# Expert low parts on two engines, a shorter batch norm chain between two phases, and unread matmuls there

**Profiler page.** How to read it: one execution, slowest core, us unless ns; L and a number is a source line. 1 busy time by engine, 2 the same in 40 slices (tenths; PEclk the granted TensorE clock), 3 DMA queues, 4 the chain that set the end, 5 groups by cost and what they waited for, 6 DMA issues and landing times.

```text
span 1617.6 us, 53791 instructions
## 1 busy us (share of the span) xinstructions
PE 1493.6 (92%) x16642; PEld 1273.2 (79%) x16642; DVE 1327.6 (82%) x4209; ACT 1252.3 (77%) x3633; POOL 1089.8 (67%) x1323
## 2 busy tenths in 40 slices
PE   3999999984899999999999999999999999999985
PEld 3888888874787888888888888888888888888874
DVE  5555555554898999999999999999999999999984
ACT  4555555531888899988999988899888999888974
POOL 3433334423777887787778888887777788888864
PEclk9999999996999999999999999999999999999997
DMA  5444444321787877777777777777777787767766
GB/s 182 143 143 143 136 139 137 134 90 65 138 157 151 163 158 161 163 157 166 170 169 168 160 151 156 163 157 164 159 160 165 174 167 164 161 149 161 163 107 118
DMA packets 599202, 243.98 MB, mean 151 GB/s; under 512 B 545906, under 2 KB 562290, under 8 KB 599154
## 3 DMA queue, kind: packets, MB, share of 16 engines
q1 hardware_dynamic: 599154, 243.38, 66.6%
HBM read 75.52 MB, written 33.55 MB: 67 GB/s over the span
## 4 chain that ended last, share of the span: by engine, by line
PE 32%; DVE 14%; ACT 9%; issue 8%; DMA 3%; SPq 3%; POOL 2%; DVEq 1%; ACTq 0%; POOLq 0%
PE ps_g L1110 16%; PE ps_g L1126 11%; ACT prob L917 5%; DMA pt<-prob 3%; DVE a L1006 3%; ACT prob L925 3%; SPq L775 2%; DVE nonzero L1014 2%; PE ps_s L1140 2%; POOL prob L848 2%; DVE partials L970 2%; DVE x L963 2%; DVE result L1040 1%; PE ps_o L1159 1%; ACT ot_raw L904 1%
## 5 line engine op out<-in xcount | busy, mean ns | idle before, releaser
L848 POOL TENSOR_TENSOR prob<-prob 128x512 f16<-128x512 f32 x512 | 593.1, 1171 | 199.5 <-ACT prob L925 186.4
L917 ACT ACTIVATE prob<-a,least 128x256 f32<-128x256 f32 x1024 | 509.6, 500 | 29.5 <-DVE least L1006 16.9
L1006 DVE CUSTOM_DVE_ANT_0 a<-ps_s,bias 128x256 f32<-128x256 f32 x1024 | 375.7, 418 | 19.9 <-DVE nonzero L1014 7.0
L1110 PE MATMUL ps_g<-h2t,attn_hi 128*128 128x256 f32 x2048 | 339.9, 289 | 6.7 <-DVE h2t L980 3.3
L1014 DVE TENSOR_REDUCE nonzero<-a 128x2 f32<-128x512 f32 x512 | 338.9, 678 | 2.6 <-issue 2.6
L925 ACT ACTIVATE prob<-prob 128x512 f16<-128x512 f32 x512 | 315.5, 622 | 16.5 <-DMA pt<-prob 7.4
L1110 PEld LDWEIGHTS ps_g<-h2t,attn_hi 128*128 128x128 f32 x2048 | 284.5, 191 | 16.2 <-DVE h2t L980 10.2
L1159 PE MATMUL ps_o<-pt,v 128*32 128x256 f16 x6144 | 189.1, 276 | 57.8 <-DMA pt<-prob 57.8
L1159 PEld LDWEIGHTS ps_o<-pt,v 128*32 128x32 bf16 x6144 | 158.6, 98 | 78.6 <-issue 66.5
L1110 PE MATMUL ps_g<-h2t,attn_lo 128*128 128x256 f32 x1024 | 207.5, 285 | 0.0
L917 ACT ACTIVATION_READ_ACCUMULATOR prob<-a,least 128x1 f32 x1024 | 193.6, 189 | 1.5 <-issue 1.5
(11 more groups left out here) (108 smaller groups left out, 2636.5 us busy)
## 6 DMA issues: line engine op xcount, KB each, us to landing
x_in<-in_x SPq DMA_DIRECT2D x32, 512.0 KB, 4.3
out_t_scratch<-out_t SPq DMA_DIRECT2D x32, 512.0 KB, 3.0
h<-in_x SPq DMA_DIRECT2D x32, 512.0 KB, 5.4
out_t<-out_t_scratch SPq DMA_DIRECT2D x32, 512.0 KB, 4.2
out<-result SPq DMA_DIRECT2D x64, 256.0 KB, 2.3
adj_t_in<-in_adj_t SPq DMA_DIRECT2D x32, 256.0 KB, 3.2
adj_in<-in_adj SPq DMA_DIRECT2D x32, 256.0 KB, 5.5
pt<-prob SPq DMA_TRANSPOSE x512, 3.3
```

The lines of the kernel that those rows point to most:

```text
L848: pool.tensor_tensor(prob16[:, h % 4, 1], prob[:, h % PROBS], prob16[:, h % 4, 0], ALU.subtract).then_inc(p_lo_ready, 1)
L917: op = act.activation(prob[:, h % PROBS, t], a[:, h % AS, t], ACT.Exp, bias=least[:, h % AS, t:t + 1], scale=-1.0, accum_out=row_sum[:, u, ...
L1006: op = dve.tensor_tensor_reduce(a[:, h % AS, t], ps_s[:, h % QUAD, t], bias[:, u, t], -1.0, BIG, ALU.add, ALU.min, least[:, h % AS, t:t + 1])
L1110: op = pe.matmul(ps_g[:, QK_BANK[t], w * N:(w + 1) * N], (attn_hi, attn_lo)[s][:, w * KT + k, t * P:(t + 1) * P], h2t[:, m, k], start=((s, ...
```

**Starting point.**

| what | value |
|---|---|
| time, median of 3 runs | 1619.68 us (1619.15 to 1620.67) |
| profiled execution: time / span | 1619.39 us / 1617.6 us |
| mean granted TensorE clock | 0.981 of full speed |
| busy share: TensorE / VectorE / ScalarE / GpSimd | 92% / 82% / 77% / 67% |

**Reference program.**

```python
def layer0(h, adj):                                   # mixture of 4 experts, one per graph
    top1 = argmax(h.mean(axis=1) @ router_w + router_b)
    out = einsum('bnm,bmk->bnk', adj, einsum('bnh,bhk->bnk', h, expert_w[top1]))
    # batch norm: mean and variance over all rows of all graphs of the same expert
    mean, var = segment sums of out, out*out over top1, divided by the rows of the expert
    return relu((out - mean[top1]) * rsqrt(var[top1] + 1e-5) * gamma[top1] + beta[top1])

def layer1(h, adj):                                   # 16 heads of 32, bias adj + adj
    a = q @ k.T * 512**-0.5 + 2 * adj
    a = where(any(a != 0, axis=-1), a, -inf);  p = softmax(a)
    return (p @ v) @ Wo.T

x = x + layer0(relu(layernorm(x)), adj)               # x: 32 graphs x 256 rows x 512
x = x + layer1(relu(layernorm(x)), adj)
```

**Change tried.** Three things. GpSimd computes every second block of `expert_lo`. In the batch norm chain the sums over graphs 0 to 30 are taken before the last graph's moments are awaited; `bn_apply` is computed for graphs 0 and 1 only at the end of phase one, and for the other 30 at the start of VectorE's phase two; the first graph's scale and shift is halved between GpSimd and ScalarE. TensorE gets 36 matmuls at its end of phase one, 12 at its start of phase two, and 16 ahead of the first `transpose_h2`, whose results nobody reads.

```diff
+KEEP = (36, 12, 16)
...
+        kept = out_moments[:].rearrange("p b k s -> p (b k s)")
+        def apply_bn_to(dve, bs, then):
+            count = bs.stop - bs.start
+            pv = kept[:, 0:E * KT * count].rearrange("p (b k e) -> p b k e", b=count, k=KT)
+            for s in range(2):
+                then(dve.tensor_tensor(pv, kept_onehot[:, :, bs]...to_broadcast([P, count, KT, E]),
+                                       eab[:, s]...to_broadcast([P, count, KT, E]), ALU.mult))
+                then(dve.tensor_reduce(bn_apply[:, s, bs], pv, AX_X, ALU.add))
...
+                def expert_low(e):                       # GpSimd
+                    for k in range(KT * e + 1, KT * (e + 1), 2):
+                        pool.wait_ge(expert_hi_ready, k + 1)
+                        pool.tensor_tensor(expert_lo[:, k], raw_w[:, k], expert_hi[:, k].bitcast(F32),
+                                           ALU.subtract).then_inc(expert_lo_pool, 1)
                 normaliser(0, 0)
+                expert_low(0)
                 normaliser(0, 1)
+                for e in range(1, E):
+                    expert_low(e)
                 split_adj(0, 0)
                 split_adj(0, 1)
...
                 def expert_low(e):                       # VectorE
-                    for k in range(KT * e, KT * (e + 1)):
+                    for k in range(KT * e, KT * (e + 1), 2):
...
                         if not more:
                             count_graphs()
+                            graph_sums(slice(0, B - 1), B - 1)
+                            return
                         dve.wait_ge(out_t_ready, b + 1)
...
+                def last_graph():
+                    dve.wait_ge(out_t_ready, B)
+                    for k in range(KT):
+                        op = dve.bn_stats(out_moments[:, B - 1, k], out_t[:, 1, k])
+                    op.then_inc(out_moments_ready, 1)
+                    graph_sums(slice(B - 1, B), B)
+                    expert_sums()
...
+                    then(dve.tensor_copy(kept_onehot, onehot))
+                    dve.wait_ge(bn_inv_step, 1)
...
+                    apply_bn_to(dve, slice(0, 2), then)
-                for s in range(2):
-                    pv = ...
-                    then(dve.tensor_tensor(pv, onehot...to_broadcast([P, B, KT, E]), eab[:, s]..., ALU.mult))
-                    then(dve.tensor_reduce(bn_apply[:, s], pv, AX_X, ALU.add))
...
                 pair(PAIRS - 1, True)                    # TensorE, end of phase one
+                pe.wait_ge(attn_lo_ready, PAIRS)
+                for n in range(KEEP[0]):
+                    pe.matmul(ps_support[:, 0], attn_hi[:, 0, 0:P], attn_hi[:, n % KT], start=True, stop=True)
...
-            for k in range(KT):                          # GpSimd, apply_bn
+            for k in range(HALF if isinstance(i, int) and b == 0 else KT):
                 op = pool.tensor_scalar(y[:, k], y[:, k], scale_shift[:, 0, k:k + 1], ...)
...
+        act.wait_ge(scale_shift_ready, 1)                # ScalarE, start of phase two
+        act.wait_ge(landed[0], 32)
+        for k in range(HALF, KT):
+            act.activation(y[:, k], y[:, k], ACT.Identity, bias=scale_shift[:, 1, k:k + 1],
+                           scale=scale_shift[:, 0, k:k + 1]).then_inc(first_y_ready, 1)
         frames(act, ...)
...
+        apply_bn_to(dve, slice(2, B), then)              # VectorE, start of phase two
         frames(dve, ...)
...
+        def keep_clock(count):                           # TensorE, phase two
+            for n in range(count):
+                pe.matmul(ps_s[:, QUAD - 1]..., attn_hi[:, 0, 0:P], attn_hi[:, n % KT], start=True, stop=True)
         def transpose_h2(i, u, half):
             if half == 0:
+                if isinstance(i, int) and b == 0:
+                    keep_clock(KEEP[2])
...
+        keep_clock(KEEP[1])
         frames(pe, steps_of(PE_AT), near, far)
```

More of the change, by code:

```diff
@@ L99, in build @@
         expert_hi_ready = sem("expert_hi_ready")
-        expert_lo_ready = sem("expert_lo_ready")
+        expert_lo_dve = sem("expert_lo_dve")
+        expert_lo_pool = sem("expert_lo_pool")
         pads_ready = sem("pads_ready")
@@ L153, in wait_alone @@
             eng.sem_inc(waits_passed, 1)
+        kept = out_moments[:].rearrange("p b k s -> p (b k s)")
+        kept_onehot = kept[:, 480:480 + E * B].rearrange("p (e b) -> p e b", e=E)
+        eab = kept[:, 480 + E * B:480 + E * B + 2 * E * KT].rearrange("p (s e k) -> p s e k", s=2, e=E)
+        def apply_bn_to(dve, bs, then):
+            count = bs.stop - bs.start
+            pv = kept[:, 0:E * KT * count].rearrange("p (b k e) -> p b k e", b=count, k=KT)
+            for s in range(2):
+                then(dve.tensor_tensor(pv, kept_onehot[:, :, bs].rearrange("p e b -> p b e").unsqueeze(2).to_broadcast([P, count, KT, E]),
+                                       eab[:, s].rearrange("p e k -> p k e").unsqueeze(1).to_broadcast([P, count, KT, E]), ALU.mult))
+                then(dve.tensor_reduce(bn_apply[:, s, bs], pv, AX_X, ALU.add))
         with ExitStack() as one:
@@ L198, in build @@
             einv = tmp(E, KT)
-            eab = tmp(2, E, KT)
             etmp = tmp(E, KT)
@@ L229, in _ @@
                 load_x(1, 0)
-                sp.wait_ge(expert_lo_ready, KT * E)
+                sp.wait_ge(expert_lo_dve, KT * E // 2)
+                sp.wait_ge(expert_lo_pool, KT * E // 2)
                 def pair(i, last):
@@ L440, in expert_low @@
                 def expert_low(e):
-                    for k in range(KT * e, KT * (e + 1)):
+                    for k in range(KT * e, KT * (e + 1), 2):
                         dve.wait_ge(expert_hi_ready, k + 1)
                         dve.tensor_tensor(expert_lo[:, k], raw_w[:, k], expert_hi[:, k].bitcast(F32),
-                                          ALU.subtract).then_inc(expert_lo_ready, 1)
+                                          ALU.subtract).then_inc(expert_lo_dve, 1)
                 row_moments(0, 0)
@@ L477, in pair, with graph_sums @@
                         op.then_inc(out_moments_ready, 1)
+                def graph_sums(bs, ready):
+                    dve.wait_ge(out_moments_ready, ready)
+                    m = out_moments[:, bs].rearrange("p b k s -> p s k b")
+                    half = float(N // 2)
+                    dve.tensor_tensor(gtmp[:, 0, :, bs], m[:, 1], m[:, 1], ALU.mult)
+                    dve.tensor_tensor(gtmp[:, 1, :, bs], m[:, 4], m[:, 4], ALU.mult)
+                    then(dve.tensor_tensor(gsum[:, 0, :, bs], m[:, 1], m[:, 4], ALU.add))
+                    then(dve.tensor_tensor(gtmp[:, 0, :, bs], gtmp[:, 0, :, bs], gtmp[:, 1, :, bs], ALU.add))
+                    then(dve.tensor_tensor(gsum[:, 1, :, bs], m[:, 2], m[:, 5], ALU.add))
+                    dve.tensor_scalar(gsum[:, 0, :, bs], gsum[:, 0, :, bs], half, None, ALU.mult)
+                    then(dve.scalar_tensor_tensor(out=gsum[:, 1, :, bs], in0=gtmp[:, 0, :, bs], scalar=half, in1=gsum[:, 1, :, bs],
+                                                  op0=ALU.mult, op1=ALU.add))
@@ new lines, in expert_sums @@
+                def expert_sums():
+                    mask = onehot.unsqueeze(2).to_broadcast([P, E, KT, B])
+                    for s in range(2):
+                        then(dve.tensor_tensor(pick, gsum[:, s].unsqueeze(1).to_broadcast([P, E, KT, B]), mask, ALU.mult))
+                        then(dve.tensor_reduce(esum[:, s], pick, AX_X, ALU.add))
+                def last_graph():
[5 more added lines that the diff above has]
+                    expert_sums()
+                    for s in range(2):
+                        then(dve.tensor_tensor(emean[:, s], esum[:, s], ecount.unsqueeze(2).to_broadcast([P, E, KT]), ALU.mult))
+                    then(dve.tensor_tensor(etmp, emean[:, 0], emean[:, 0], ALU.mult))
+                    then(dve.tensor_tensor(evar, emean[:, 1], etmp, ALU.subtract))
+                    dve.tensor_scalar(evar, evar, BN_EPS, None, ALU.add).then_inc(bn_var_ready, 1)
+                    then(dve.tensor_copy(kept_onehot, onehot))
+                    dve.wait_ge(bn_inv_step, 1)
+                    then(dve.tensor_tensor(eab[:, 0], einv, bn_gb[:, 0], ALU.mult))
+                    then(dve.tensor_tensor(etmp, emean[:, 0], eab[:, 0], ALU.mult))
+                    then(dve.tensor_tensor(eab[:, 1], bn_gb[:, 1], etmp, ALU.subtract))
+                    apply_bn_to(dve, slice(0, 2), then)
@@ L482, in _ @@
                 pair(PAIRS - 1, True)
[L485 to L496, removed]
-                for s in range(2):
-                    then(dve.tensor_tensor(pick, gsum[:, s].unsqueeze(1).to_broadcast([P, E, KT, B]), mask, ALU.mult))
-                    then(dve.tensor_reduce(esum[:, s], pick, AX_X, ALU.add))
@@ L500, in _ @@
[L500 to L513, removed]
-                    then(dve.tensor_reduce(bn_apply[:, s], pv, AX_X, ALU.add))
+                last_graph()
@@ L574, in _ @@
```

(24 more changed lines are left out.)

**Predicted.** TensorE's waits for serial work at both ends of phase one were taken as the bound. Gains of 1 + 3.5 + 3 = 7.5 us if the clock holds, 1 + 1 + 3 = 5 if it falls: 1614.2 us, range 1610.0 to 1617.6.

**Outcome.** Slower: a run takes 2.3% more time than it did.

The changed kernel takes 1657.27 us in the median of 5 runs (1655.88 to 1658.33) against 1620.36 us before: 1.0231 times the time before, 95% interval 1.0219 to 1.0243, so 37 us slower. The forecast was 1614.2 us. The profiled execution has a span of 1656.0 us against 1617.6.

What follows compares the result with a forecast made beforehand.

Steps and rivals of the forecast that it cites:

- the prediction's first sentence: At both ends of phase one TensorE waits for serial work, so what leaves those chains should leave the total.
- The slower case: Clock stays down through the 12 and 16 unread matmuls, delaying second transposes by 2 us: 1622 us, chance of slower 0.04.
- Start: First expert matmul, waiting for VectorE's last low part at 26.8 us: sharing blocks with GpSimd gains about 1 us.
- Chain: Batch norm chain between the phases: 0.6 us from early sums, 2.7 from shrunken operations, GpSimd's halving mostly hidden; together 3.5 us.
- Clock: TensorE behind the chain: full clock gains 3 us in projections and transposes; the 12 likelier at half clock, shrinking 3.5 to 1.

Runs made afterwards that it cites:

- 3,062: Loop start of the changed kernel without its 64 unread matmuls, 2 instructions later than in the kernel before: 1616.34 us, 0.9984 of the time before.

**Why the prediction was wrong.**

The prediction summed three gains at the two ends of phase one to 5 or 7.5 us and forecast 1614.2 us, with a range of 1610.0 to 1617.6; measured were 1657.27 us.

**The main cause: the position of TensorE's phase-two loop in its program.** The step that failed is the prediction's first sentence, that what leaves the chains should leave the total. It took for granted that code which the diff does not touch runs as before, and so put the place of the added instructions in TensorE's program at nothing. But the 64 unread matmuls and two more instructions moved the start of TensorE's loop of phase two from instruction 3,060 to 3,190, and from there on each pass fetched the loop's 1,892 instructions anew: nine packets of 16 KB a pass, where before none came between the first and the last branch. A pass of two graphs takes 77.73 us in place of 74.50; 13 times 3.23 is 42 us, less 3.8 us gained ahead of the loop. Both directions were tried. The old kernel with nothing but 130 idle instructions in two waits of TensorE, which put its loop at 3,190, took 1665.15 us, 46 us more than before. The changed kernel with 126 idle instructions in the same waits, which put its loop at 3,316 (256 behind 3,060, one packet's worth), took 1615.26 us, 0.9969 of the time before (0.9952 to 0.9985), which lies within the forecast's range. Its gain there, 3.5 us against the 1618.71 us of the kernel before measured beside it, is still less than the 5 to 7.5 us of the sum.

Why the position decides is in part inferred. 1,892 instructions at 256 to a packet are 7.4 packets, so by its start the loop lies in eight or in nine of them. In the slow kernels nine are fetched a pass; in the kernel before the last fetches ahead of the loop's end come in its first pass, and then the loop runs from what is held. The Trainium skill ("Runtime: NRT & Kernel Launch", section "Instruction fetch mechanics") says that TensorE's instruction memory holds 128 KiB, 2,048 instructions, and is refilled in blocks of 16 KiB; that is eight blocks. The trace's packets of 16 KB agree, and the 13 passes of 1,892 instructions without a fetch in the kernel before show that at least so much is held; the size of the memory itself no run here shows. The same section of the Trainium skill says that a taken branch whose target is not in the current window of two pages of instructions makes the engine fetch the target page before it goes on. Where the code is fetched anew the trace agrees, with a median of 550 ns for the branch against 216 before; but in the kernel before the branch went back 1,892 instructions, more than seven packets' worth, 13 times without a fetch, so here more than two such pages were held. Two alignments alone were tried: 3,060, 3,062 and 3,316 leave 244 to 246 when divided by 256, and hold; 3,190 leaves 118, and does not. Where the blocks begin against these numbers, and at which starts between them the step lies, no run shows.

How the fetches cost 3.2 us a pass: from 600 to 1500 us TensorE stopped for issue for 11.7 us, about 1.0 us a pass, and waited for the transposed probabilities 2.1 us a graph where it had waited 1.3, another 1.6 us a pass. ScalarE, too, waited for the transposes, 27.7 us in 43 waits, where none is listed before. Of the packets of 256 bytes in that stretch, nearly all of them the transposes', 1,592 took more than 0.5 us, against 289 before, and 1,113 of them overlapped an instruction packet in time, though instruction packets were under way for only 114 of the 900 us. This points to the fetches' standing beside the transposes on the DMA engines and making some of them late; on which DMA engine a packet ran the runs do not show. The clock was lower as well (0.98 in that stretch, 1.00 before). How the three depend on each other was not separated: in the old kernel with the 130 idle instructions the stops were only 2.7 us, the wait 2.45 us a graph, and the pass just as long.

**The slower case that it named was not the one.** That case had the clock stay down through the 12 and the 16 unread matmuls. The clock was up by 380 us; the 16 took 3.90 us, at full clock.

**Start, "about 1 us gained": mis-sized, 0.15 us.** GpSimd's blocks were priced at 1.27 us or somewhat more; the last four took 1.6 us each beside VectorE, and the first expert matmul moved from 27.67 to 27.52 us. The trace of the kernel before had this price: at 21.61 us, with VectorE at work beside it, a subtraction of the same shape took GpSimd 1.59 us.

**Chain, 3.5 us: right as far as the chain goes.** It ended at 372.20 in place of 375.76 us. But not all of it was handed on. GpSimd's small copy into `scale_shift`, right behind the chain, took 1.05 us while VectorE's first deferred operation ran, where it had taken 0.19 us with VectorE idle; the prediction had put nothing for that. Halving GpSimd's work on the first graph gained 0.3 us: two operations took 1.87 us where four had taken 2.17, as VectorE's deferred work and ScalarE's half ran beside them; that this gain mostly hides was foreseen. Without the unread matmuls the first residual came 2.9 us earlier than before.

**Clock.** That the 12 unread matmuls ahead of phase two would run at half clock for most of their time and leave about 1 us of the chain's gain was right: they took 4.55 us, and 1.4 us was left at the first residual. The 3 us from a full clock behind them were mis-sized for the changed kernel: the clock fell again there (0.73 from 385 to 390 us), and from the first residual to the first scores it took 16.95 us in place of 18.41, a gain of 1.5 us. In the changed kernel with the 126 idle instructions the clock stayed at 1.00 from 380 us, that stretch took 15.43 us, a gain of 3.0 us, and the first scores led by 4.2 us in all. Why the clock fell in the one and not in the other no run shows. At the end even that is not told apart from leaving the matmuls out, with which the kernel took 1616.34 us (0.9974 to 0.9995 of before).

**What to carry to other kernels.**

Here a loop of 1,892 instructions had a good and a bad place to begin, and an edit ahead of it, on the same engine, moved it from one to the other. So read the instruction queue's packets on the page, before and after, as soon as an edit changes an engine's instruction count. If fetches appear inside the loop, put idle instructions into a wait ahead of it until the loop is back on its old alignment (here 126 of them, worth 42 us), and only then judge the edit. Leaving the added instructions out also cures it, and so blames the wrong thing.

**What the runs showed of the hardware.**

- A program's 130 extra instructions ahead of a loop, of no cost themselves, made the loop 3.24 us longer a pass (77.74 against 74.50), with nine instruction packets of 16 KB in each pass where there had been none.
- With those instructions as the only edit, the packets of the data queue, the same 599,154, took 71.4% of the DMA engines' time in place of 66.6%, of a longer span (1659.8 us against 1617.6).
- A semaphore increment that waits for nothing took TensorE 0.152 us, 126 of them 19.1 us.
- GpSimd's 128x512 subtraction took 1.27 us alone and 1.6 us beside VectorE's; its copy of 128x8 took 0.19 us alone and 1.05 us beside a VectorE multiplication of 0.98 us that began with it; its scaling of 128x256 took 0.55 us each before and 0.56 and 1.33 us beside VectorE's deferred batch norm work, with ScalarE's half of the scaling at the same time.
